# Loading a transposed copy of the input and reordering hand-overs in a two-layer decoder kernel

**Profile.** How to read it: one execution, slowest core, us unless ns; L and a number is a source line. 1 busy time by engine, 2 the same in 40 slices (tenths; PEclk the granted TensorE clock), 3 DMA queues, 4 the chain that set the end, 5 groups by cost and what they waited for, 6 DMA issues and landing times.

```text
span 884.1 us, 22438 instructions
## 1 busy us (share of the span) xinstructions
PE 839.0 (95%) x9192; PEld 681.0 (77%) x9192; DVE 578.3 (65%) x1519; ACT 430.5 (49%) x1101; POOL 260.4 (29%) x310
## 2 busy tenths in 40 slices
PE   6999999999999999999998999899999999999995
PEld 4777777665556787777776778889998899889983
DVE  3555666657786676577775636995576657656776
ACT  4254344457865244455555435452654365346632
POOL 1121332358985732012222348730000100010001
PEclk9999999999999999999999999999999999999998
DMA  7400000122221210000000112320000010000001
GB/s 232 160 27 15 21 14 22 47 74 81 59 82 37 63 28 7 19 22 17 18 19 26 30 32 79 107 86 26 1 1 2 2 48 1 2 1 25 1 2 47
DMA packets 20085, 35.05 MB, mean 40 GB/s; under 512 B 3120, under 2 KB 7344, under 8 KB 19728
## 3 DMA queue, kind: packets, MB, share of 16 engines
q1 hardware_dynamic: 19936, 33.56, 12.6%
q10 hardware_dynamic: 48, 0.07, 0.0%
HBM read 29.16 MB, written 2.10 MB: 35 GB/s over the span
## 4 chain that ended last, share of the span: by engine, by line
PE 76%; DVE 13%; ACT 3%; issue 3%; POOL 2%; DMA 1%; SPq 1%; POOLq 0%; DVEq 0%; ACTq 0%
PE bank L759 17%; PE bank L761 15%; PE bank L760 15%; PE bank L880 6%; PE bank L1151 4%; DVE tank L2358 3%; PE bank L901 3%; PE bank L1015 2%; PE bank L854 2%; DVE tank L2368 2%; PE bank L885 2%; DVE tank L2143 1%; PE bank L839 1%; PE bank L1002 1%; SPq L681 1%
## 5 line engine op out<-in xcount | busy, mean ns | idle before, releaser
L759 PE MATMUL bank<-wr,hTl 128*128 128x512 f32 (+3 forms) x472 | 188.7, 400 | 5.3 <-DVE wr L2072 2.7
L761 PE MATMUL bank<-wr,hTh 128*128 128x512 f32 (+3 forms) x472 | 180.4, 382 | 0.0
L760 PE MATMUL bank<-wr,hTh 128*128 128x512 f32 (+3 forms) x472 | 179.7, 381 | 0.0
L2143 DVE TENSOR_REDUCE tank<-bank 128x4 f32<-128x512 f32 x128 | 82.2, 684 | 49.9 <-PE bank L854 49.9
L759 PEld LDWEIGHTS bank<-wr,hTl 128*128 128x128 f32 (+1 forms) x472 | 89.2, 189 | 30.1 <-issue 11.6
L1420 ACT ACTIVATE pT<-bank 128x512 f32<-128x512 f32 x128 | 70.2, 606 | 82.3 <-PE bank L854 82.3
L761 PEld LDWEIGHTS bank<-wr,hTh 128*128 128x128 f32 (+1 forms) x472 | 89.1, 189 | 17.1
L760 PEld LDWEIGHTS bank<-wr,hTh 128*128 128x128 f32 (+1 forms) x472 | 89.5, 190 | 15.1 <-issue 1.0
L880 PE MATMUL bank<-qk 32*128 32x128 f32 x1024 | 74.7, 284 | 11.1 <-DVE tank L2143 4.4
L880 PEld LDWEIGHTS bank<-qk 32*128 32x128 f32 x1024 | 62.7, 187 | 28.2 <-issue 21.6
L885 PE MATMUL bank<-qk 32*128 32x128 f32 x1024 | 74.7, 284 | 0.3 <-DMA qk<-tank 0.3
(11 more groups left out here) (242 smaller groups left out, 1824.0 us busy)
## 6 DMA issues: line engine op xcount, KB each, us to landing
raw<-w_qkv_dram SPq DMA_DIRECT2D x12, 256.0 KB, 3.0
raw<-w_xq_dram SPq DMA_DIRECT2D x16, 192.0 KB, 2.4
raw<-w_xo_dram SPq DMA_DIRECT2D x12, 256.0 KB, 2.8
x_all<-x_dram SPq DMA_DIRECT2D x8, 256.0 KB, 6.8
cin<-ctx_dram SPq DMA_DIRECT2D x8, 256.0 KB, 3.0
cin<-ctxT_dram SPq DMA_DIRECT2D x8, 256.0 KB, 2.9
out_dram<-x_all SPq DMA_DIRECT2D x8, 256.0 KB, 2.0
qk<-extra_dram SPq DMA_DIRECT2D x124, 16.0 KB
```

The costliest lines, as they stand in the source:

```text
L759: mm(dst, lhs[1], rhs[0], start=start, stop=False)
L760: mm(dst, lhs[0], rhs[1], start=False, stop=False)
L761: return mm(dst, lhs[0], rhs[0], start=False, stop=stop)
L2143: v.tensor_reduce(nm[b % 2][:, at:at + KT], s_bank[n][:, :].rearrange("p (m t) -> p m t", m=KT), AX, ALU.max, negate=True).then_inc(max_re ...
```

**Old kernel.**

| What | Before |
|---|---|
| median of three runs | 886.73 us |
| the profiled execution: time, span | 885.86 us, 884.1 us |
| TensorE busy | 839.0 us (95%) |
| VectorE busy | 578.3 us (65%) |
| ScalarE busy | 430.5 us (49%) |
| GpSimd busy | 260.4 us (29%) |
| chain that ended last | TensorE 76%, VectorE 13%, ScalarE 3% |

**Computes.**

```python
def attn(x, Wq, bq, ...):            # 32 heads of 16, causal
    q, k, v = x @ Wq.T + bq, x @ Wk.T + bk, x @ Wv.T + bv
    att = softmax(where(causal, q @ k.T / sqrt(16), -inf))
    return (att @ v) @ Wo.T + bo
...
corr = ifft(fft(q) * conj(fft(k)))   # autocorrelation of x with the context
w, idx = top_k(corr, 9); w = softmax(w)
out = sum_i w_i * v[min(idx_i + pos, L - 1)]
...
x = _layernorm(x + attn0(x))
x = _layernorm(x + autocorrelation(x, ctx, ctx))
x = _layernorm(x + lora_experts(x))       # top 2 of 28
x = _layernorm(x + attn1(x))              # q and k normalized, ALiBi
x = _layernorm(x + cross_attn(x, ctx))    # 16 heads, 4 key heads of 96
x = _layernorm(x + multi_head_lora(x))
return x
```

**Change tried.** The host gives a second copy of `x`, transposed by batch (`xT`). In the first attention it is loaded into the two context buffers (`cin`), split from there, and not transposed on TensorE; the rotation of the two banks has one use fewer per batch, and the context's first loads move to the end of that attention. The identity and the rows of `x` are loaded later. The second half of the rest of v's weights (and of the output's) is subtracted behind the maxima of the next step. The extra rows of the last batch's second half are issued by ScalarE, in both layers; in the second layer ScalarE also writes q's second half of that batch a step later. In the autocorrelation the x spectrum of batch 3 stands ahead of its context's. The orders at the end of the second attention and at the end of the kernel differ.

```diff
@@ bank rotation
-                    if of_step(i, kind) is not None:
+                    if of_step(i, kind) is not None and (l, kind) != (0, "x"):
@@ SyncE
+            def load_turned(b):
+                if b >= SLOTS:
+                    sp.wait_ge(x_rows, batch(0, b - SLOTS))
+                sp.dma_start(cin[b % SLOTS][:, :], row(a["xT"], b)).then_inc(xt_loaded[b % SLOTS], 16)
-            load_x(0)
-            sp.dma_start(ident[:, :], a["masks"][:, 0:P]).then_inc(x_loaded[0], 16)
+            load_turned(0)
...
-            load_x(1)
+            sp.dma_start(ident[:, :], a["masks"][:, 0:P]).then_inc(x_loaded[0], 16)
+            load_turned(1)
+            load_x(0)
...
+            load_x(1)
             load_x(2)
...
-                    if (l, b, e) != (0, 0, 0):
+                    if (l, b, e) != (0, 0, 0) and (b, e) != (B - 1, 1):
...
+                        for s in both:
+                            sp.wait_ge(x_rows, batch(0, B - SLOTS + s))
+                            load_context(a["ctx"], s, s)
...
-                        for s in both:
-                            load_context(a["ctx"], s, s)
+                    if l == 0 and of_step(i - 1, "x") is not None and of_step(i - 1, "x") + SLOTS < B:
+                        load_turned(of_step(i - 1, "x") + SLOTS)
@@ TensorE
+                if l == 0 and b == 0:
+                    pe.wait_ge(x_loaded[0], 32)          # in rows_turned
...
-                if of_step(i, "x") is not None:
+                if l == 1 and of_step(i, "x") is not None:
                     x_rows_turned(l, b + 2)
...
+            x_spectrum(3)
             even_spectrum(3)
-            x_spectrum(3)
             odd_spectrum(3)
...
+            attention_out(1, B - 1)
             cross_kept_values(0, 1, 1)
-            attention_out(1, B - 1)
...
+            routes_and_low(TRIPS - 1, 1)
             low_to_rank(TRIPS - 1, 0)
-            routes_and_low(TRIPS - 1, 1)
@@ ScalarE
+                if l == 0:                               # in x_rows_split
+                    act.wait_ge(xt_loaded[b % SLOTS], 16 * (b // SLOTS + 1))
+                    if b >= RING:
+                        u = m_uses[0, "v", b - RING]
+                        act.wait_ge(m_full[u % 2], u // 2 + 1)
+                    copy(x_place(l, b)[0], tiles(cin[b % SLOTS][:, :])).then_inc(x_rows_hi, 1)
+                    return
...
+            def extra_rows_of_last(l):
+                act.wait_ge(qk_rows, batch(l, B - 1, 2, 2))
+                for g in range(GROUPS):
+                    at = g * PAD + 1
+                    act.dma_start(qk[(B - 1) % RING][at:at + 4, 1:4:2, :, :], a["extra"][l, 1, g]).then_inc(extra_loaded[(B - 1) % 2], 16)
...
+                if l == 1 and of_step(i - 1, "qT") == B - 1:
+                    qk_split(l, 0, B - 1, (1,))
+                if of_step(i - 1, "kT") == B - 1:
+                    extra_rows_of_last(l)
...
-                    qk_split(l, 0, b + 1)
+                    qk_split(l, 0, b + 1, (0,) if l == 1 and b + 1 == B - 1 else range(2))
...
+            o_split(1, B - 1)
             cross_kept_values(0, 1, 0)
             cross_kept_values(0, 0, 0)
-            o_split(1, B - 1)
+            context_split(0, 0)
             cross_kept_values(0, 1, 1)
-            context_split(0, 0)
...
             xT_copied(TRIPS - 1, 0, 1)
+            xT_copied(TRIPS - 1, 1, 1)
             route_exp(TRIPS - 1, 0)
-            xT_copied(TRIPS - 1, 1, 1)
@@ VectorE
-                v.tensor_tensor(lo, tiles(m_bank[u % 2][:, :]), f32(hi), ALU.subtract).then_inc(x_rows, 1)
+                rows = cin[b % SLOTS] if l == 0 else m_bank[m_uses[l, "x", b] % 2]
+                v.tensor_tensor(lo, tiles(rows[:, :]), f32(hi), ALU.subtract).then_inc(x_rows, 1)
...
+            def first_weights(i, e):
+                dve.wait_ge(w0_hi, W0_TILES + 2 * (i - 2) + e + 1)
+                v.tensor_tensor(half_w0(i, 1, e), raw_half(i, e), f32(half_w0(i, 0, e)), ALU.subtract).then_inc(w0_ready, 1)
...
                 if scored(i):
                     maxima(l, i)
+                if l == 0 and i - 1 in W0_STEPS:
+                    first_weights(2 + W0_STEPS.index(i - 1), 1)
...
-                    first_weights(2 + W0_STEPS.index(i))
+                    first_weights(2 + W0_STEPS.index(i), 0)
...
+            weighed(1, B - 1)
             add_branch(1, B - 2)
-            weighed(1, B - 1)
+            context_split(0, 1)
             cross_q(0, 0)
             row_moments(1, B - 2)
-            context_split(0, 1)
+            add_branch(1, B - 1)
             context_split(0, 0)
-            add_branch(1, B - 1)
...
             routed(TRIPS - 1, 0)
+            routes(TRIPS - 1, 1)
             ff_moments(TRIPS - 2, 0)
-            routes(TRIPS - 1, 1)
+            routed(TRIPS - 1, 1)
             ff_moments(TRIPS - 2, 1)
-            routed(TRIPS - 1, 1)
```

More of the change, by code:

```diff
@@ L318, in decoder @@
         x_third = sem("x_third")
+        xt_loaded = per_slot("xt_loaded")
         x_rest = sem("x_rest")
@@ L801, in x_rows_turned @@
             def x_rows_turned(l, b):
[L803 to L812, removed]
+                pe.wait_ge(x_ready[b % 2], seq(b // 2, MOE))
+                if b < SLOTS:
+                    pe.wait_ge(mixture_ready, B)
                 u = m_uses[l, "x", b]
@@ L1374, in first_weights, with qk_split @@
                     copy(half_w0(i, 0, e), raw_half(i, e)).then_inc(w0_hi, 1)
-            def qk_split(l, i, b):
+            def qk_split(l, i, b, parts=range(2)):
                 u = m_uses[l, ("qT", "kT")[i], b]
@@ L1385, in qk_split @@
                     act.wait_ge(w0_ready, W0_TILES + 2)
-                for e in range(2):
+                for e in parts:
                     if l == 0:
@@ L1393, in qk_split @@
                                      bias=qk_shift[:, i, e, m:m + 1], scale=qk_scale[:, i, e, m:m + 1])
-                ins.then_inc(qk_rows, 1)
+                if 1 in parts:
+                    ins.then_inc(qk_rows, 1)
             def extra_rows_of_first():
@@ L1784, in add_bias @@
             def add_bias(b):
-                u = m_uses[0, "x", b]
-                pool.wait_ge(m_full[u % 2], u // 2 + 1)
+                if b < SLOTS:
+                    pool.wait_ge(x_loaded[b], 32 if b == 0 else 16)
+                elif b < RING:
+                    pool.wait_ge(x_third, 16)
+                else:
+                    pool.wait_ge(x_rest, 16 * (B - RING))
                 nc.gpsimd.tensor_tensor(x_all[:, b, :], x_all[:, b, :], bo_row, ALU.add).then_inc(x_biased, 1)
@@ L2061, in x_rows_rest @@
             def x_rows_rest(l, b):
-                u = m_uses[l, "x", b]
                 dve.wait_ge(x_rows_hi, batch(l, b))
                 hi, lo = x_place(l, b)
-                v.tensor_tensor(lo, tiles(m_bank[u % 2][:, :]), f32(hi), ALU.subtract).then_inc(x_rows, 1)
+                rows = cin[b % SLOTS] if l == 0 else m_bank[m_uses[l, "x", b] % 2]
+                v.tensor_tensor(lo, tiles(rows[:, :]), f32(hi), ALU.subtract).then_inc(x_rows, 1)
             def first_tiles(i):
@@ L2565 @@
     consts = shape_constants()
-    turned = i["ctx_4096"].transpose(0, 2, 1).reshape(B, KT, P, L).transpose(0, 2, 1, 3).reshape(B, P, D)
+    turned, x_turned = [i[n].transpose(0, 2, 1).reshape(B, KT, P, L).transpose(0, 2, 1, 3).reshape(B, P, D) for n in ("ctx_4096", "x")]
     lora_a = i["L0_ffn_lora_A"].reshape(NE * ER, D)
@@ L2573 @@
     arrays = {
-        "x": i["x"], "ctx": i["ctx_4096"], "ctxT": turned,
+        "x": i["x"], "xT": x_turned, "ctx": i["ctx_4096"], "ctxT": turned,
         **{"w0_" + n: features_first(i[f"L0_attn_W{n}"]).reshape(P, KT * D) for n in "qkvo"},
```

**After the run.** Change in run time: -1.1%.

| | Before | After |
|---|---|---|
| median of four runs each | 886.80 us | 877.42 us (876.66 to 878.51) |
| ratio, 95% interval | | 0.9888 (0.9872 to 0.9905) |
| the profiled execution: time, span | 885.86, 884.1 us | 878.51, 876.7 us |
| TensorE busy | 839.0 us | 838.7 us |

The account below looks back on a forecast made before the run. The prediction took TensorE, busy 95% of the span, to bound the kernel; its terms summed to 8.7 us, from 886.7 to 878.0 us, range 874.5 to 882.5, with 0.92 for faster by over 0.2%.

Parts of the forecast that it names:

- the transposes of x: First attention: a batch's four cost 0.59 us on the chain; eight batches go, five counted, 2.9 us saved.
- The extra rows: Scores wait 3.5 us in two places for extra rows; with transfers on two queues, 1.7 us counted as saved.
- The end of the second attention: End of the second attention, put at 0.5 us saved together with the earlier weights at the start.
- The start: Earlier weights, 64 KB of identity no longer ahead; 0.5 us saved together with the end of the second attention.
- two dangers: x's first rows late, TensorE standing about 5 us; bank rotation costing 1 us in each of eight batches: 891 us; slower: 0.03.
- The x spectrum ahead of its context: Odd spectrum's 1.8 us wait should mostly go, but the pipeline on ScalarE and GpSimd can give it back: 0.9 us.
- The orders at the end of the kernel: At the kernel's end two waits of 1.5 us overlap better: 1.0 us saved.
- Half of the weights behind the maxima: Half of the weight subtractions leave the way of the maxima, twice; scores wait 4.4 us in all; 1.7 us counted.

**Why the prediction was right in time, and wrong in its terms.**

**Main cause.** The kernel became faster because two hand-overs around the last batch of the second attention no longer stop TensorE: the extra rows come over two queues, and the work at the end of that attention stands in the order in which its inputs come. These two alone took the kernel from 887.5 to 881.2 us (ratio 0.9923, 0.9896 to 0.9951), most of the whole change's 0.9888. The prediction had given the largest share to the transposes of x; x loaded turned, alone, brought nothing that the time shows (0.9999, 0.9978 to 1.0020), which leaves no room for the 2.9 us counted.

**The extra rows were sized too small: 1.7 us predicted, 4.4 us in the traces.** The prediction took 3.5 us of waits for these rows and counted half of it. That step failed twice: 2.8 us of the wait went (3.5 to 0.7), and the clock behind it was not counted. SyncE before, in the second attention (start, duration, what):

```profile
474.28 5.32 SPq L681 DMA_DIRECT2D qk<-extra_dram  x8
```

TensorE before, at the scores that need these rows (start, duration, what, and in brackets the idle time before it and what ended it):

```profile
478.41 0.33 PE L847 MATMUL bank<-ident,tank 128*128 128x128 f32 x1 [0.27 <-DVE tank L2143]
481.28 0.38 PE L880 MATMUL bank<-qk 32*128 32x128 f32 x2 [2.54 <-DMA qk<-extra_dram]
...
483.38 0.79 PE L759 MATMUL bank<-wr,hTl 128*128 128x512 f32 x1
...
487.22 0.38 PE L880 MATMUL bank<-qk 32*128 32x128 f32 x2
```

SyncE after, and ScalarE's queue after, which issues the other four beside it:

```profile
472.63 2.94 SPq L690 DMA_DIRECT2D qk<-extra_dram  x4
```

```profile
472.64 0.66 ACTq L1423 DMA_DIRECT2D qk<-extra_dram  x1
472.89 0.69 ACT L1442 ACTIVATE pT<-bank 128x512 f32<-128x512 f32 x1
473.33 1.97 ACTq L1423 DMA_DIRECT2D qk<-extra_dram  x3
```

TensorE after, the same scores and the projection behind them:

```profile
476.52 0.33 PE L854 MATMUL bank<-ident,tank 128*128 128x128 f32 x1 [0.27 <-DVE tank L2172]
477.54 0.38 PE L887 MATMUL bank<-qk 32*128 32x128 f32 x2 [0.69 <-DMA qk<-extra_dram]
...
478.97 0.50 PE L771 MATMUL bank<-wr,hTl 128*128 128x512 f32 x1
...
481.97 0.38 PE L887 MATMUL bank<-qk 32*128 32x128 f32 x2
```

From the turned maxima to the scores it took 2.87 us before and 1.02 after: 1.85 us of wait. With 1.0 us in the first attention that makes 4.4 us; with this hand-over undone, rows back on one queue, the changed kernel took 882.89 us, 5.0 more by the ratios. On two issuers the Trainium skill ("DMA: Bandwidth & Descriptors", section "Issuing engines are not separate DMA queues") says that issuing from several engines at once saves only the time on the sequencer. The trace agrees that issuing time was saved, 5.32 us for eight issues on one against 2.94 for four beside each other. That it is usually small relative to the transfer, as the Trainium skill's section adds, does not hold for this row of eight: before, the scores started 1.68 us after the end of the last issue, and the issuing had taken 5.32.

**The end of the second attention was sized too small: at most 0.5 us predicted, 2.8 us in the traces.** TensorE before, where it stood (start, duration, what, and in brackets the idle time before it and what ended it):

```profile
524.41 0.41 PE L759 MATMUL bank<-wr,hTl 128*128 128x384 f32 x1 [0.97 <-issue]
...
531.09 0.51 PE L759 MATMUL bank<-hTh,wr 128*128 128x512 f32 x1 [1.51 <-DVE hTl L2329]
```

These 2.5 us are gone after. The 1.51 us stood in the list of TensorE's waits, but the prediction sized no wait for this part of the change and put it among the leftovers. With the orders put back the waits came back as 0.97 and 2.47 us, and the timeline fell 3.6 us further behind there. The time of that kernel, 2.4 us more by the ratios, has an interval that overlaps with the changed kernel's, so this size rests on the traces.

**The transposes were sized too large: 2.9 us predicted, 1.1 to 1.2 us in the traces, too little to show in the time.** The prediction counted the 0.59 us that a batch's four transposes took on the chain, for five batches. Two steps failed. The 0.59 us are less on TensorE's time, since the next products start before these end (the last four started at 122.96 us, the next product at 123.37): 0.4 us a batch went. And of the five counted, two stood in front of a wait for the maxima. Scores right behind the transposes of batches 3 and 4 waited 0.39 and 0.26 us before, and 0.84 and 0.73 us after: the work went and the wait grew. Only batches 5, 6 and 7 gave 0.4 us each.

**The start was predicted to win some tenths and lost 2.0 us by the maxima of batch 0.** The prediction had two dangers in view, late rows of x and the rotation of the banks; neither shows in the list of waits. What it missed is the clock. TensorE before, at the first scores (start, duration, what, and in brackets the idle time before it and what ended it):

```profile
24.92 1.16 PE L880 MATMUL bank<-qk 32*128 32x128 f32 x16 [0.53 <-issue]
...
28.63 1.16 PE L880 MATMUL bank<-qk 32*128 32x128 f32 x16 [1.31 <-DVE tank L2143]
...
33.38 1.16 PE L880 MATMUL bank<-qk 32*128 32x128 f32 x16
```

TensorE after:

```profile
24.88 1.16 PE L887 MATMUL bank<-qk 32*128 32x128 f32 x16 [0.84 <-issue]
...
27.65 2.08 PE L887 MATMUL bank<-qk 32*128 32x128 f32 x16 [0.81 <-DVE tank L2172]
...
35.36 1.16 PE L887 MATMUL bank<-qk 32*128 32x128 f32 x16
```

At the first scores the two are level, although a 128x512 product took 0.63 us until 13.5 us in the changed kernel and until 10.6 in the kernel before, and 0.39 from then on (the granted clock reads 1.00 in both stretches). At the second scores the changed kernel is 1.0 us ahead, at the third 2.0 us behind. In between, from 27.2 to 34.1 us, its clock was half (0.52). The clock falls between 27 and 30 us in all four traces in which x comes turned and no products are added, and in none of the three in which TensorE transposes x. The waits alone do not tell when: before, one of 1.31 us at 28.6 us left the clock full. With added products in the gaps the clock stayed at 1.00 there, and TensorE turned the first maxima 3.4 us earlier than in the changed kernel, so this loss is one of the clock and not of loads. The time of that kernel, 876.36 us against 877.42, points the same way, but its interval (0.9848 to 0.9897) overlaps with 0.9872 to 0.9905. The Trainium skill ("TensorE: Matmul & The Clock Gate", section "Part 1: The HAM clock gate") says that the gate is set by how busy TensorE has been recently; the rows of the start agree, 0.52 without the added products and 1.00 with them. The longer slow stretch before 13.5 us is not the doing of the missing transposes: with x transposed again from 3.8 us on it lasted until 13.3 us, and with x loaded turned alone until 11.7. Its cause stays open.

**The other terms.** The x spectrum ahead of its context brought 0.9 us as predicted (0.9): the 1.8 us wait went, one of 1.4 us came at the next x spectrum; by the table the stretch gained 0.9 us. The orders at the end of the kernel brought some 0.2 us, not 1.0: TensorE's two waits of 1.5 us on VectorE are gone, but three of 0.68, 0.62 and 1.06 us came, two of them for copies of ScalarE. Half of the weights behind the maxima was counted at 1.7 us; a wait of 1.31 us for the maxima became 0.81, and one of 0.79 us went, 1.3 us together. The sum of these waits fell by 0.4 us only (4.4 to 4.0), since the two behind the transposes grew by 0.9. With x loaded turned but the weights not split, the waits at these two places were 1.73 and 0.30 us, 1.2 us more than in the changed kernel, which agrees. The effect of these three parts on the time was not isolated.

**The sum.** 8.7 us predicted and 9.4 measured agree by luck: the two hand-overs were sized 5 us too small, and what was too large or missing makes up for it (1.8 us for the transposes, 0.8 for the end of the kernel, 0.4 for the weights, some 2.3 for a start that went the other way, about 1 us at half clock in the cross-attention). By the stages of the table the start lost 2.0 us and the stretch to batch 5 won them back; the last batch of the first attention gave 1.0 us, the x spectrum 0.9, the last batch of the second attention 3.3, the end of that attention 2.8, the end of the kernel 0.3, and the cross-attention took 0.9: 7.4 us, the difference of the spans.

**What to carry to other kernels.**

Before a wait of a nearly saturated TensorE is priced, look at the granted clock behind it: an idle stretch can cost its length again in products at half speed, and it is then worth nearly twice what the list of waits says. Work taken from TensorE counts only where the next instruction is not waiting for another engine, and taking away work near gaps can cost the clock, as at 27 us here; read the idle time right behind the work to be removed. A long run of small transfers from one engine can hold up whoever needs the last of them by the issuing time of all; here a second issuer brought it from 5.32 to 2.94 us.

**What was not expected of the hardware.**

The clock fell without any long wait: in the changed kernel the longest idle stretch of the 10 us before 27.2 us was 0.84 us. And it does not fall at the same places in each kernel: TensorE's wait in the cross-attention, at 549 to 557 us, was 1.60 us before with the clock full behind it, and 1.96 us after with the clock half from 549.5 to 552.9 us, which took back about 1 us of the gain there. The length of that wait does not decide it by itself: with the orders at the end of the second attention put back it was 1.94 us, and the clock stayed full.
